# A relation table held in three 16-bit parts instead of two 32-bit ones, gathered and summed tile by tile in a graph network kernel

## The edit

The table holds each product as three 16-bit parts (a high one, the next, and what remains), 384 bytes a row instead of 512. In the table stage the float product of a block stays as it is; ScalarE makes the high part, VectorE the remainder in float, ScalarE the middle part, VectorE the low part. The stage is written out for all 49 blocks instead of a loop over chunks; the transposes read the features directly, without ScalarE's staging copies, and those of a run are issued behind the products of the run two before it. In the loop of the second stage, the gathered rows and the 0/1 matrices are 16 bits wide, each tile takes two products (the low part in 64 columns of weights, the two others in 128) instead of one float product, and the eight tiles of a group stand one by one in steps 0 to 7 of each twelve. VectorE makes a group's 0/1 matrices one batch of four steps earlier than before, relative to the dense steps, and adds the group's window one batch later, or at the end of the iteration's last batch. The branch that doesn't run is changed to match, and is left out here.

```diff
     parts_made, remainders = sem("h_parts_made"), sem("h_remainders_made")
-    staged, turned, ht_ready, block_made, by_scalar, by_vector = (sem(n) for n in (
-        "h_staged", "h_turned", "ht_ready", "table_made", "copied_by_scalar", "copied_by_vector"))
+    turned, ht_ready, block_made = (sem(n) for n in ("h_turned", "ht_ready", "table_made"))
+    high_made, rest_made, mid_made, low_made = (sem(f"table_{n}_made") for n in ("high", "rest", "mid", "low"))
     stored = [sem(f"table_stored{i}") for i in range(2)]
     RF = z.R * z.D
+
+    runs = [(CHUNK * i + b0, n) for i in range(z.NB // CHUNK) for b0, n in HALVES]
+    run_of = [k for k, (_, n) in enumerate(runs) for _ in range(n)]
     with ExitStack() as ctx:
         sb = lambda n, s: ctx.enter_context(nc.sbuf_tensor(n, s, F32))
-        hs = [sb(f"hs{i}", [P, n, z.D]) for i, (_, n) in enumerate(HALVES)]
         ht = [sb(f"ht{i}", [z.D, n * P]) for i, (_, n) in enumerate(HALVES)]
         rest = sb("h_rest", [P, CHUNK, z.D])
-        tab = [ctx.enter_context(nc.sbuf_tensor(f"tab{i}", [P, n, z.R, 2, z.D], F32R)) for i, (_, n) in enumerate(HALVES)]
+        table_rest = sb("table_rest", [P, 3, RF])
+        tab = [ctx.enter_context(nc.sbuf_tensor(f"tab{i}", [P, n, z.R, PIECES, z.D], BF16)) for i, (_, n) in enumerate(HALVES)]
         tb = [ctx.enter_context(nc.psum_tensor(f"h_turn{i}", [P, BANK], F32)) for i in range(2)]
         bank = [ctx.enter_context(nc.psum_tensor(f"table{i}", [P, BANK], F32)) for i in range(4)]
 
+        def piece(b, k):
+            run = run_of[b]
+            return tab[run % 2][:, b - runs[run][0], :, k, :]
+
+        by_type = lambda ap: ap.rearrange("p (r f) -> p r f", f=z.D)
+
         with nc.Block() as block:
 
             @block.tensor
             def _(t):
-                for s, n in ((turned, 2), (ht_ready, 2), (by_vector, 4)):
-                    t.sem_inc(s, n)
-                with t.Fori(0, z.NB // CHUNK) as i:
-                    for h, (b0, n) in enumerate(HALVES):
-                        t.wait_ge(staged, 2 * i + (h + 1))
-                        t.wait_ge(ht_ready, 2 * i + (h + 1))
-                        t.nop(nofuse=True)
-                        for j in range(n):
-                            mm = t.transpose(tb[h][0:z.D, j * P:(j + 1) * P], hs[h][:, j, :], m.ident[:, :])
-                        mm.then_inc(turned, 1)
-                    for h, (b0, n) in enumerate(HALVES):
-                        t.wait_ge(ht_ready, 2 * i + (h + 3))
-                        for j in range(n):
-                            at = b0 + j
-                            t.wait_ge(by_vector, CHUNK * i + (at + 1 + (at < CHUNK - 4)))
-                            t.matmul(bank[at % 4][:, 0:RF], ht[h][:, j * P:(j + 1) * P],
-                                     m.w3[0:z.D, :, :].rearrange("d r f -> d (r f)"), start=True, stop=True
-                                     ).then_inc(block_made, 1)
+                def turn(k):
+                    first, n = runs[k]
+                    if k >= 2:
+                        t.wait_ge(ht_ready, k - 1)
+                    for j in range(n):
+                        mm = t.transpose(tb[k % 2][0:z.D, j * P:(j + 1) * P], m.h[:, first + j, :], m.ident[:, :])
+                    mm.then_inc(turned, 1)
+
+                turn(0)
+                turn(1)
+                for k, (first, n) in enumerate(runs):
+                    t.wait_ge(ht_ready, k + 1)
+                    for j in range(n):
+                        b = first + j
+                        if b >= 4:
+                            t.wait_ge(rest_made, b - 3)
+                        t.matmul(bank[b % 4][:, 0:RF], ht[k % 2][:, j * P:(j + 1) * P],
+                                 m.w3[0:z.D, :, :].rearrange("d r f -> d (r f)"), start=True, stop=True
+                                 ).then_inc(block_made, 1)
+                    if k + 2 < len(runs):
+                        turn(k + 2)
 
             @block.scalar
             def _(a):
-                def cut(i, k):
-                    at = bass.ds(CHUNK * i, CHUNK)
-                    if k > 0:
-                        a.wait_ge(remainders, i + 1)
-                    a.activation(m.halves[:, at, k, :], m.h[:, at, :] if k == 0 else rest[:, :, :], ACT.Copy,
-                                 scale=H_SCALE if k == 0 else LOW_SCALE).then_inc(parts_made, 1)
-
-                def stage_blocks(i):
-                    for h, (b0, n) in enumerate(HALVES):
-                        a.wait_ge(turned, 2 * i + (h + 1))
-                        a.copy(hs[h][:, :, :], m.h[:, bass.ds(CHUNK * i + b0, n), :]).then_inc(staged, 1)
-
-                def one(i, more):
-                    cut(i, 0)
-                    for h, (b0, n) in enumerate(HALVES):
-                        a.wait_ge(stored[h], 16 * i + 16)
-                        for j in range(n):
-                            a.wait_ge(block_made, CHUNK * i + (b0 + j + 1))
-                            a.copy(tab[h][:, j, :, 0, :], bank[(b0 + j) % 4][:, 0:RF].rearrange("p (r f) -> p r f", f=z.D)
-                                   ).then_inc(by_scalar, 1)
-                        if h == 0:
-                            if more:
-                                stage_blocks(i + 1)
-                            cut(i, 1)
-
-                stage_blocks(0)
-                with a.Fori(0, z.NB // CHUNK - 1) as i:
-                    one(i, True)
-                one(z.NB // CHUNK - 1, False)
+                def cut(k, half):
+                    first, n = runs[k]
+                    if half == 1:
+                        a.wait_ge(remainders, k + 1)
+                    a.activation(m.halves[:, first:first + n, half, :], m.h[:, first:first + n, :] if half == 0 else rest[:, 0:n, :],
+                                 ACT.Copy, scale=H_SCALE if half == 0 else LOW_SCALE).then_inc(parts_made, 1)
+
+                def high(b):
+                    if runs[run_of[b]][0] == b and run_of[b] >= 2:
+                        a.wait_ge(stored[run_of[b] % 2], 16 * (run_of[b] // 2))
+                    a.wait_ge(block_made, b + 1)
+                    a.copy(piece(b, 0), by_type(bank[b % 4][:, 0:RF])).then_inc(high_made, 1)
+
+                def mid(b):
+                    a.wait_ge(rest_made, b + 1)
+                    a.copy(piece(b, 1), by_type(table_rest[:, b % 3, :])).then_inc(mid_made, 1)
+
+                for k, (first, n) in enumerate(runs):
+                    cut(k, 0)
+                    for b in range(first, first + n):
+                        high(b)
+                        if b > 0:
+                            mid(b - 1)
+                    cut(k, 1)
+                mid(z.NB - 1)
 
             @block.vector
             def _(v):
-                def remainder(i):
-
-                    at = bass.ds(CHUNK * i, CHUNK)
-                    v.wait_ge(parts_made, 2 * i + 1)
-                    v.scalar_tensor_tensor(out=rest[:, :, :], in0=m.h[:, at, :], scalar=H_SCALE, in1=m.halves[:, at, 0, :],
+                def copy_turned(k):
+                    n = runs[k][1]
+                    v.wait_ge(turned, k + 1)
+                    v.tensor_copy(ht[k % 2][:, :], tb[k % 2][0:z.D, 0:n * P]).then_inc(ht_ready, 1)
+
+                def remainder(k):
+                    first, n = runs[k]
+                    v.wait_ge(parts_made, 2 * k + 1)
+                    v.scalar_tensor_tensor(out=rest[:, 0:n, :], in0=m.h[:, first:first + n, :], scalar=H_SCALE,
+                                           in1=m.halves[:, first:first + n, 0, :],
                                            op0=ALU.mult, op1=ALU.subtract).then_inc(remainders, 1)
 
-                def scale(i):
-
-                    at = bass.ds(CHUNK * i, CHUNK)
-                    v.tensor_tensor(m.h[:, at, :], m.h[:, at, :], bcast(factor_h[:, at], 2, [P, CHUNK, z.D]), ALU.mult)
-
-
+                def scale(k):
+                    first, n = runs[k]
+                    at = slice(first, first + n)
+                    v.tensor_tensor(m.h[:, at, :], m.h[:, at, :], bcast(factor_h[:, at], 2, [P, n, z.D]), ALU.mult)
+
+                def take_rest(b):
+                    v.wait_ge(high_made, b + 1)
+                    if b >= 3:
+                        v.wait_ge(low_made, b - 2)
+                    v.tensor_tensor(by_type(table_rest[:, b % 3, :]), by_type(bank[b % 4][:, 0:RF]), piece(b, 0),
+                                    ALU.subtract).then_inc(rest_made, 1)
+
+                def low(b):
+                    v.wait_ge(mid_made, b + 1)
+                    v.tensor_tensor(piece(b, 2), by_type(table_rest[:, b % 3, :]), piece(b, 1), ALU.subtract).then_inc(low_made, 1)
 
                 c = Steps(v, m.steps)
                 some, factor_h, factor_m = (m.stat[:, k, :] for k in range(3))
+                copy_turned(0)
+                copy_turned(1)
                 c.did(v.tensor_scalar(some, m.deg_in[:, :], 0.0, None, ALU.is_gt))
```

(95 more changed lines are left out.)

## The program it belongs to

```python
def _L1_gnn_ref(features, weight_r, src, dst, etype):
    c = 0.2
    deg = jax.ops.segment_sum(jnp.ones(dst.shape, dtype=features.dtype), dst, num_segments=N)
    hw = jnp.einsum('nd,rdf->rnf', features, weight_r)
    msg = hw[etype, src] / deg[dst][:, None]
    M = jax.ops.segment_sum(msg, dst, num_segments=N)
    updated = jax.nn.relu(c * features + (1.0 - c) * M)
    return jnp.where((deg > 0)[:, None], updated, features)
...
h = jnp.maximum(_layernorm(x, axis=-1), 0.0)
x = x + _L0_gnn_ref(h, src, dst, L0_gnn_W1_1, L0_gnn_W2_1, L0_gnn_W1_2, L0_gnn_W2_2)
h = jnp.maximum(_layernorm(x, axis=-1), 0.0)
x = x + _L1_gnn_ref(h, L1_gnn_weight_r, src, dst, edge_type_8)
```

## Where the time went without the edit

| | before |
|---|---|
| time, median of 3 runs | 2408.97 us (2407.22 to 2409.05) |
| the profiled execution, its own time | 2406.61 us |
| its span | 2404.5 us |
| busy: PE, PEld | 2198.1 us (91%), 1712.1 us (71%) |
| busy: DVE, ACT, POOL | 1457.2 us (61%), 1451.4 us (60%), 1029.0 us (43%) |
| gathers (L1318) | 896, 1027 ns each, from 1158.5 to 2350.7 us |
| table stores (L1165) | 14, 6.6 us (2048 KB) and 5.3 us (1536 KB) from issue to landing |
| DMA, whole span | 332.27 MB, mean 138 GB/s |

### Its profile

The page is one execution under the profiler, slowest core; times in us unless marked ns, Lnnn a source line. Parts: engine busy times, 40 slices in busy tenths (PEclk is TensorE's granted clock), DMA queues, the critical chain, the costliest instruction groups (busy, mean ns, idle before and its releaser), DMA issues.

```text
span 2404.5 us, 60966 instructions
## 1 busy us (share of the span) xinstructions
PE 2198.1 (91%) x22294; PEld 1712.1 (71%) x22294; DVE 1457.2 (61%) x3013; ACT 1451.4 (60%) x2395; POOL 1029.0 (43%) x958
## 2 busy tenths in 40 slices
PE   1788888879997999879899999999999999999997
PEld 1455555569996999843577777777777777777776
DVE  8899999931115000464666676666666666666663
ACT  0799798730003000023788788787888888788783
POOL 2122511000000000000577777777777777777770
PEclk9899999999995999755899999999999999999997
DMA  4355444479982999436211111111111111111111
GB/s 108 141 200 208 196 195 196 189 302 357 355 336 81 357 364 354 154 122 244 93 50 50 49 49 50 49 49 50 49 49 50 49 49 50 49 49 50 49 49 35
DMA packets 75047, 332.27 MB, mean 138 GB/s; under 512 B 26506, under 2 KB 28042, under 8 KB 62314
## 3 DMA queue, kind: packets, MB, share of 16 engines
q1 hardware_dynamic: 41694, 267.34, 28.9%
q0 software_dynamic: 30240, 61.99, 9.8%
q10 hardware_dynamic: 3036, 1.93, 0.4%
HBM read 223.61 MB, written 107.57 MB: 138 GB/s over the span
## 4 chain that ended last, share of the span: by engine, by line
PE 51%; DVE 0%; issue 0%; ACT 0%; DVEq 0%; ACTq 0%
PE pair_bank L1438 22%; PE general_turn_relation L1451 10%; PE unit_bank L1451 10%; PE window L1465 5%; PE general_acc_relation L1476 3%; PE window L1459 1%; PE window L1507 0%; PE unit_bank L1507 0%; DVE general_sums_relation L1386 0%; DVE general_hot_relation L1346 0%; DVE tile_base L1346 0%; DVE src_index L1342 0%; ACT pair_fields L1253 0%; DVE s L1413 0%; ACT general_place_relation L1297 0%
## 5 line engine op out<-in xcount | busy, mean ns | idle before, releaser
L1318 POOL DMA_INDIRECT gathered_rows<-relation_rows,row_index x896 | 920.3, 1027 | 1027.1 <-issue 1018.9
L1438 PE MATMUL pair_bank<-general_hot_relation,src_index 128*128 128x392 bf16 x1824 | 461.3, 335 | 10.8 <-DVE general_hot_relation L1346 10.1
L866 PE MATMUL sums<-parts,a_in 128*128 128x193 bf16 x4802 | 425.3, 250 | 36.6 <-DMA a_in<-adjacency 32.6
L866 PEld LDWEIGHTS sums<-parts,a_in 128*128 128x128 bf16 x4802 | 417.5, 142 | 44.6 <-DMA a_in<-adjacency 20.4
L1253 ACT CAST pair_fields<-pair_bank 128x784 f16<-128x784 f32 x456 | 337.5, 827 | 143.6 <-PE pair_bank L1438 143.6
L1253 ACT CAST s<-pair_bank 128x784 f16<-128x784 f32 x456 | 337.7, 825 | 73.5 <-PE pair_bank L1438 73.5
L596 ACT CAST a_buf<-pair 128x784 bf16<-128x784 f32 x392 | 318.1, 833 | 55.6 <-PE pair L555 45.1
L1253 ACT CAST unit_a<-pair_bank 128x784 f16<-128x784 f32 x456 | 331.7, 826 | 0.0
L1346 DVE TENSOR_SCALAR general_hot_relation<-iota_pair,pair_keys 128x784 bf16<-128x784 f16 x912 | 326.7, 419 | 0.0
L1342 DVE TENSOR_TENSOR src_index<-iota,pair_low 128x512 bf16<-128x512 bf16 x342 | 146.0, 427 | 198.6 <-PE pair_bank L1438 189.2
L501 DVE TENSOR_TENSOR low_hot_buf<-iota,fields_twice 128x2048 bf16<-128x2048 bf16 x196 | 239.5, 1222 | 19.2 <-PE pair L555 11.3
(11 more groups left out here) (208 smaller groups left out, 2846.7 us busy)
## 6 DMA issues: line engine op xcount, KB each, us to landing
a_in<-adjacency SPq DMA_DIRECT2D x98, 1568.0 KB, 8.5
adjacency<-a_buf SPq DMA_DIRECT2D x98, 784.0 KB, 3.3
relation_rows<-tab SPq DMA_DIRECT2D x7, 2048.0 KB, 6.6
gathered_rows<-relation_rows,row_index POOLq DMA_INDIRECT x896
relation_rows<-tab SPq DMA_DIRECT2D x7, 1536.0 KB, 5.3
edge_fields<-edge_field SPq DMA_DIRECT2D x1, 1568.0 KB, 7.0
out<-s SPq DMA_DIRECT2D x1, 1536.0 KB
pair_fields<-edge_fields,pair_row POOLq DMA_INDIRECT x49, 3.4
```

Source lines behind the costliest of these rows:

```text
L866: mm = t.matmul(bank[u][:, 0:cols], a_in[:, u, k::z.NB], m.parts[:, k, :], start=(k == 0), stop=(k == z.NB - 1))
L1318: g.indirect_dma_start(rows[:, k, j, :], None, table, bass.IndirectOffsetOnAxis(ap=m.row_index[:, at:at + 1], axis=0)).then_inc(rows_in[k] ...
L1438: mm = t.matmul(pair_bank[n % 2][:, c, 0:z.KEYS], low[:, n // BATCH % DEPTH, n % BATCH, :], keys[n // BATCH % DEPTH][:, n % BATCH, c * z.K ...
```

## Measured

The kernel now needs 5.8% more time.

The changed kernel takes 2546.26 us (median of 4, 2543.21 to 2552.70) against 2408.09 us for the kernel before (median of 4, 2404.94 to 2409.05). The ratio is 1.058, with a 95% interval of 1.0556 to 1.0603: 138 us slower. The profiled execution took 2547.61 us, with a span of 2545.5 us.

A forecast was written before the change was run, and what follows sets the result against it. The prediction took TensorE to bound the table stage and GpSimd's gathers the changed loop: 2409 less 6 (table stage), less 25 (loop), plus 2, so about 2380 us, 8 in 10 between 2348 and 2402.

The forecast's parts named there:

- Two products per tile for 0.11 us: Dense loop: half-width products come every 0.055 us, so a tile's two cost 0.11 us, a little under the old 0.12.
- TensorE alone would come down to some 40 us an iteration: Dense loop: by TensorE alone, 2.4 us less an iteration, 67 us in all; not expected to arrive.
- The gathers take over as the limit, at 41.55 us for 32: Dense loop: TensorE catches up with GpSimd's gathers, then waits for rows; 28 times 0.9, 25 us less.
- Spreading the tiles feeds ScalarE: Dense loop: four bursts of about 1 us each starve ScalarE; products spread over eight steps no longer do.
- The table stage: Before the loop: idle time and waits around transposes go, 3 to 8 us less over seven chunks, say 6.
- The slow end: Dense loop: reshuffled VectorE work delays gathers to 1.35 us, iteration 43.2 us, kernel near 2424 us; slower given 0.09.

## Afterwards

### Why the prediction was wrong

**The main cause.** The change was slower by 138 us because each gathered tile now has one product with 64 columns of weights among products with 128, and TensorE stops at each change of width. In the traces products of equal width follow each other every 0.056 us; from 128 to 64 columns it took 0.160 us, from 64 to 128 0.176 us. A change thus costs about 0.11 us, a tile two, an iteration of 32 tiles 7 us, and 28 iterations 197 us, an estimate, of which the rest of the change gave back some 59. With only the narrow product widened to 128 columns (more columns, the same number of products) the kernel fell from 2546.3 to 2429.3 us, and two products took 0.11 us in place of 0.34; with half of the gathers left out as well, so that TensorE no longer waits for rows, it fell to 2356.9, 189 us in all. With the same products put in one step per group, it took 2594.9 us with the two widths in turn and 2415.7 us with them sorted by width. The two other explanations fell: with the narrow product sent to columns of its own the kernel took 2560.8 us and the stop was unchanged, so the shared columns don't matter; and the cost of a tile was 0.33 us with nothing between the tiles, so their standing singly isn't the cause. The narrow product also writes 64 partitions of the bank in place of 128, and which of the two makes TensorE stop, no run shows. The Trainium skill says under "TensorEngine Tiling (Array Packing)", section Tiling Modes, that a change of the tiling mode drains TensorE, and lists 128x64 as another mode than 128x128. The traces fit that, with 0.11 us for each change, but no run shows that the stop is this drain.

**Two products per tile for 0.11 us.** This is the step that failed. The prediction took the pitch of f16 products with 128 columns (six in 0.33 us) for a pair of which one has 64, and gave the change of width nothing. The measured cost was 0.34 us, three times as much. The term was 32 times 0.11 = 3.5 us an iteration; it was 10.9 us. With equal widths the prediction's number was exact.

**TensorE alone would come down to some 40 us an iteration.** In the kernel as changed an iteration was 47.51 us. For equal widths the direction was right and the size too large: with the narrow product widened and half of the gathers left out an iteration took 40.78 us, so 1.66 us less than before in place of the 2.4 forecast.

**The gathers take over as the limit, at 41.55 us for 32.** In the changed kernel this never came into play: GpSimd itself waited for TensorE, 118 us in all by the profile. It does hold once TensorE is faster, in kind but not in size. With the narrow product widened, TensorE waited for rows for up to 1.84 us at a time. But the pace was 1.36 us a gather, 43.5 us for 32, not 1.30, and the kernel ended at 2429.3 us, above the kernel before: with equal widths alone the forecast 25 us didn't come. The 41.55 us came from a stretch soon after the start, near the shortest that 32 gathers took anywhere in that kernel (41.38). Later 32 gathers took 42.44 us, exactly as long as an iteration (the prediction's 33 in an iteration are 32; the window cuts one), and GpSimd had nothing in hand: no gap before a gather was longer than the usual 0.30 us. What keeps the gathers and TensorE in step there, though neither is seen to be held up by the other, stays open.

**Spreading the tiles feeds ScalarE.** It does, but brings nothing while the gathers set the pace: with the placement alone put into the kernel before, ScalarE's waits for pair products fell from 171 to 126 us (1300 to 2300 us), yet the kernel took 2415.2 us, 0.4% more than before (1.0025 to 1.0057). In that trace TensorE waits for rows, 32 us in all, where the kernel before had 0.4 us of idle time at all its 896 tile products.

**The table stage.** Forecast 6 us less; from the scaling of `h` to the first gather it went from 118.7 to 115.5 us, 3 us less. TensorE is busy there throughout (14.00 us of 14.00), still at the half clock. The direction was right and the term small. (TensorE's 13.95 us for seven blocks are 2.0 us a block, not the 1.9 that the prediction had.)

**The slow end.** The prediction named a slower case, gathers delayed to 1.35 us each, near 2424 us. That is nearly what the kernel does once the width is cured (1.36 us, 2429 us). In the changed kernel it wasn't the cause, and the stop of TensorE had no place in the range.

### What to carry to other kernels

Before splitting a product, look at the shapes of the weights beside it: one product of another width costs two stops, here 0.22 us, four times its own 0.056; pad it to the neighbours' width, or sort the products by width. When a busy engine is to be relieved, look first whether the engine that feeds it ever pauses, and over the whole loop, not in one good stretch: here GpSimd's gathers followed each other without a pause, 42.44 us for 32, beside TensorE's 42.44 us an iteration, so a faster TensorE could bring next to nothing.

### What the runs showed of the hardware

- A narrower product isn't cheaper to have: 64 columns of weights among 128 made a pair of products take 0.34 us, 128 columns 0.11 us. Eight narrow products in a row start 0.056 us apart, like eight wide ones; only the change costs.
- Not every wait of TensorE lowers its clock. In the trace with the widened product the six f16 products behind a wait of 1.79 us took 0.80 us in place of 0.50, and the granted clock of that iteration's window was 0.97 in place of 1.00: TensorE went at half clock for a while. Behind another wait of 1.79 us, one iteration earlier, the clock stayed at 1.00. It fell in this way behind six of the 47 waits, so a wait for rows can cost more than its length.
- A gather takes 0.94 us at least, and mostly little more, with nothing to wait for; single ones take 1.8 to 2.7 us. The long ones lie beside VectorE's float comparison of 1.21 us: in the kernel before, a gather that starts at 1302.58 takes 1.83 us, the comparison runs from 1302.38; with the widened product, a gather at 1609.73 takes 2.09 us, the comparison runs from 1609.46. Counted over the whole traces, gathers that overlap a comparison took 1.19 us on the average before and 1.36 with the widened product, all others 0.98 in both. That makes up the whole difference between the two paces, 1.332 and 1.361 us. The Trainium skill's "GPSIMD Engine Reference", section Key points, has GpSimd share its SBUF interfaces with VectorE and names contention with VectorE's instructions that have two SBUF inputs. The traces fit that, but no run took the comparison away, so that it is the cause stays unproven.
- Rows of 384 bytes are not gathered faster than rows of 512. Where TensorE waited for rows, so that the gathers went at their own pace, it was 1.361 us a gather with 384 bytes (widened product) and 1.345 with 512 (spread tiles); the shortest gather was 0.94 us with either.
